# Two decoder layers on one core: a longer lag in the last FFN's second pass, the context's scale chain over TensorE, ternary weights one per step, context maxima in the cross attention

## The chip, the cores and the metric

One core of a Trainium2 chip runs the whole program. The metric is the device time in microseconds from start to end of one execution; lower is better. The core has TensorE (matrix products, called PE in the profile, its weight loads PEld), VectorE (DVE), ScalarE (ACT), GpSimd (POOL) and SyncE (SP), which issues the DMAs.

## The reference

x is 128 sequences of 64 tokens of 128 features (8192 tokens); a context has 64 positions of 96 features for each sequence. Six blocks follow one another, each `x = x + block(layernorm(x))`:

1. self attention with 16 heads of 8 and a relative bias added after the softmax, then a layernorm of its output;
2. cross attention on the context, 16 heads of 8;
3. a "shrink" FFN: 128 to 64 features, each of these through 16 ReLU units of its own, back to 128;
4. causal self attention with ALiBi slopes;
5. a fused attention whose linear layers are "bitnet": `w_scale = mean|W|`, weights `sign(W) * (|W| > 0.5 w_scale)` (ternary), `i_scale = max|x| / 127`, input `round(x / i_scale)`, product times `w_scale * i_scale`. The context passes two such layers in a row (d2v, img), each of which needs the maximum over the whole of its input; two attention rounds follow, then a 256 to 512 layer with ReLU (f1) and a 512 to 128 layer (f2);
6. a mixture of 16 experts (top 2) with two shared ones.

## The kernel before

The tokens are 64 tiles of 128 (two sequences each), or 16 groups of 512. x stays in SBUF throughout. Each stage is a block in which every engine runs its own program of the steps `s`; the piece of work of tile t with lag k is issued in step t + k, so the programs of all engines are software pipelines. An engine runs its instructions in the order of this text, and waits on semaphores.

**Blocks 1 and 2** are one call of `attention` with 128 tiles: 64 of block 1, then 64 of block 2. In step s TensorE computes `score(s)` (L256), turns the exponents' input of tile s-1 (`turn_p`, L280), mixes tile s-2 (`mix`, L304), turns and projects tiles s-3 and s-4 (L323, L327), and then does one of four front pieces (turn, keys, queries, values; L216, L230, L221, L240), one in each of four steps. VectorE computes in step s the statistics of tile s-5 (L558), the row maxima (L510) and the difference (L513) of tile s, the update of x (L533), and the division (L523, L525). `score(s+1)` waits for L513 of tile s.

**Block 3** is `shrink_ffn`: 25 steps, a group each. VectorE in a step: `copy_gT` (L971), `update` (L976, L979), `copy_sT` and `split` (L953 to L966), `copy_ht` (L948), and then `beside(s)`, which holds work for block 5: the absolute sums of the weights (L983), the maximum of each of the 16 pieces of the loaded context (`ctx_max`, L1016, steps 2 to 17), a reduction over partitions by two TensorE transposes and a row on VectorE (`over_row`, L988, L990; TensorE L880, L884, with a wait in `across_read`) at W_AT = 12 for the weights and at C_AT = 19 for the context, and the ternary weights (L1008, L1011), two a step in steps 14 to 17.

**Block 4** is `attention` again with 64 tiles, and beside it the context's two bitnet layers, called the chain: in pass n a piece i of 512 tokens is rounded on ScalarE in step i + 24n (L485), clipped on GpSimd (L756), multiplied on TensorE with lag 3 (L271), moved by ScalarE (L491), and its maximum taken by VectorE with lag 4 (L537); pass 2 rounds the result, and VectorE takes averages with lag 4 (L541). Between the passes VectorE reduces the 16 maxima to one per partition in step 20 + 24n (L634), GpSimd reduces over partitions (`partition_all_reduce`, L760), and `ctx_scale` three steps later works out the scales (L549).

**Block 5** has short stages; the last is `bit_ffn`, whose second pass starts at L1509. A group of 512 tokens is four quarters c of 128 hidden units. For each TensorE computes `hidden(g, c)` (two matmuls of 512 columns, L1509, L1510) into one of four PSUM banks; ScalarE applies the ReLU (L1546); VectorE quantises quarters 1 to 3 (L1556) and GpSimd quarter 0 (L1587); `down(g, j)` (L1519 and four of L1521) for the 128 tokens j needs all four quarters of its group, and two PSUM banks hold its output. `update` (L1561) adds that to x, `stats` (L1567) takes the statistics. TensorE's order is hidden(g, c), down(g-1, c) for c = 0 to 3, which is a lag of four quarters. `down(g, 0)` waits for `update(g-2)`.

**Block 6** is `experts`: in step s TensorE computes gate and up products of group s in five parts (L1656, L1657), turns the routing weights of a pair of groups at the first part of each even group (`turn_comb`, L1650), then `down` of group s-1 (L1664) and the turn and router product of later groups (L1633, L1642). Routing on VectorE is `shift` (L1735, L1737), then `exps` on ScalarE (L1696), then `route` (L1741 to L1757). ScalarE runs `exps` after `copy_ht` (L1692) of the same step.

Of the kernel before, what the change touches and what calls it, by code (L numbers as in the profile page):

```python
# [11 lines left out]
P = 128  # L12
# [95 lines left out]
def attention(nc, sb, ps, sem, layers, loaded=None, d=None):  # L108
# [34 lines left out]
    s_call, s_cs, s_av = S("c_allmax"), S("c_scaled"), S("c_averaged")  # L143
# [5 lines left out]
    FIRST, LAST, CHAIN, BIAS_AT = -1, 12 if causal else 6, NG + 8, 20  # L149
# [7 lines left out]
    def chunk(s, lag):  # L157


        for n in range(3):  # L160
            i = s - lag - CHAIN * n
            if causal and 0 <= i < NG:
                return n, i
        return None, None

    def scaled(s):
        return s // CHAIN if causal and s >= 0 and s % CHAIN == NG + 4 and s // CHAIN < 2 else None
# [33 lines left out]
    with nc.Block() as block:  # L201
        @block.tensor
        def _(pe):
# [39 lines left out]
            def score(t):  # L243
# [14 lines left out]
                if causal:  # L258
                    for r in range(4):
                        mm = pe.matmul(ps[r][:, 0:256], lhsT=sb["row_of"][:], rhs=sb["alibi"][:, 256 * r:256 * r + 256],  # L260
                                       start=False, stop=True)
                mm.then_inc(s_sc, 1)
# [242 lines left out]
        def _(dve):  # L505
            def shift(t):
                dve.wait_ge(s_sc, t + 1)
                after(dve, s_pt, t - 1)
# [30 lines left out]

            def ctx_average(i):  # L540
# [6 lines left out]
            def ctx_scale(n):  # L547
                dve.wait_ge(s_call, n + 1)
                dve.tensor_scalar(sb["isc"][:], sb["amaxall"][:], 1e-8, 1.0 / 127.0, ALU.max, ALU.mult).then_inc(s_cs, 1)  # L549
# [41 lines left out]
            def program(s):  # L591
# [32 lines left out]
                if t is not None:  # L624
                    finish(t)
                n, i = chunk(s, 4)
# [4 lines left out]
                n = scaled(s)  # L631
# [3 lines left out]
                n = scaled(s - 3)  # L635
# [17 lines left out]
            if paired:  # L653
                dve.memset(sb["eps_o"][:], 1e-3).then_inc(s_eps, 1)
# [3 lines left out]
        def _(pool):  # L658
# [89 lines left out]
            def quantise_ctx(s):  # L748
# [8 lines left out]
                n = scaled(s)  # L757
                if n is not None:
                    pool.wait_ge(s_cm, (NG + 1) * (n + 1))
                    pool.partition_all_reduce(sb["amaxall"][:], sb["amax"][:], P, bass.bass_isa.ReduceOp.max).then_inc(s_call, 1)  # L760
# [7 lines left out]
            for s in range(4 * NG - 10, NT):  # L768
                quantise_ctx(s)
# [25 lines left out]
def shrink_ffn(nc, sb, ps, sem):  # L795
# [17 lines left out]
    LAST, W_AT, C_AT = 9, 12, 19  # L813
# [8 lines left out]
    with nc.Block() as block:  # L822
        @block.tensor
        def _(pe):
# [48 lines left out]
            def across(s):  # L873
                for n, (first, width, src) in enumerate(((W_AT, len(WS), sb["wsum"]), (C_AT, 1, sb["amax"]))):
                    if s == first:
                        pe.wait_ge(s_sum, len(WS))
                        if n:
                            pe.wait_ge(s_cmax, NG + 1)
# [59 lines left out]
        def _(dve):  # L938
# [76 lines left out]
            def ctx_max(i):  # L1015
                dve.tensor_reduce(out=sb["stat"][0:CTX, i:i + 1], in_=sb["G1"][0:CTX, 512 * i:512 * i + 512], axis=AX.X,  # L1016
                                  op=ALU.max, apply_absolute_value=True).then_inc(s_cmax, 1)

# [8 lines left out]
            def beside(s):  # L1027
                if s == 1:
                    dve.memset(sb["wsum"][:], 0.0)
                    dve.memset(sb["roundc"][:], ROUND)  # L1030
                    dve.memset(sb["stat"][:], 0.0).then_inc(s_zero, 1)
# [3 lines left out]
                if 2 <= s < 2 + NG:  # L1035
                    ctx_max(s - 2)
# [4 lines left out]
                if W_AT + 2 <= s < W_AT + 6:  # L1041
                    for i in range(2 * (s - W_AT - 2), min(2 * (s - W_AT - 1), len(names))):
                        ternary(i, names[i])
                if s == C_AT - 1:
                    dve.wait_ge(s_cmax, NG)
# [371 lines left out]
def bit_ffn(nc, sb, ps, sem, fused, qx):  # L1417
# [77 lines left out]
    LAST = 3  # L1495
# [8 lines left out]
    with nc.Block() as block:  # L1504
        @block.tensor
        def _(pe):
# [19 lines left out]
            def program(s):  # L1526
                new, old = at(s, 0), at(s, 1)
                for c in range(NC):
                    if new is not None:
                        hidden(new, c)  # L1530
                    if old is not None:
                        down(old, c)
# [17 lines left out]
        def _(dve):  # L1550
# [18 lines left out]
            def program(s):  # L1569
                for lag, do in ((3, stats), (2, update), (0, quantise)):  # L1570
# [20 lines left out]
def experts(nc, sb, ps, sem, out, scratch):  # L1591
# [29 lines left out]
    with nc.Block() as block:  # L1621
# [67 lines left out]
        def _(act):  # L1689
# [19 lines left out]
            for s in range(-1, NG):  # L1709
                g = group(s, 0)  # L1710
                for c in range(NC):
                    if g is not None:
                        silu(g, c)
                    if g is not None and g % 2 == 0 and c == (2 if g == 0 else 0):
                        copy_comb(g // 2)
                for n in range(NG):
                    if turned_at(n) == s:
                        copy_ht(n)
                for q in range(NQ):
                    if shifted_at(q) == s:  # L1720
# [427 lines left out]
```

## Time and profile before

| | |
|---|---|
| runs | 1499.22, 1504.85, 1508.99 us (median 1504.85) |
| profiled execution | 1503.69 us, span in its trace 1501.9 us, mean granted clock 0.961 |
| busy | PE 90%, PEld 60%, DVE 78%, ACT 55%, POOL 38% |
| blocks 1 and 2 | up to about 543 us |
| block 3 | about 547 to 689 us |
| block 4 | about 692 to 1010 us |
| block 5 | about 1011 to 1245 us; second pass from 1180.0 us |
| block 6 | about 1246 us to the end |

Times within the trace are microseconds from the start of the span. A row of the timeline gives start, length, engine, line, and in brackets how long the engine had been idle and which instruction it was released by. "The granted clock" is TensorE's, as a share of 2.4 GHz; 0.50 is 1.2 GHz. Instructions on one engine overlap a little, so the cost of one in a queue is the distance of two starts.

### The profile page before, as it was taken

What the parts mean: (1) busy time and instruction counts of PE and PEld (TensorE: products, weight loads), DVE (VectorE), ACT (ScalarE), POOL (GpSimd) and SP (SyncE); (2) the same over time, 40 slices, a digit from 0 to 9 for tenths busy, and PEclk for the clock granted to TensorE, in tenths of its full rate; (3) what the DMA queues carried; (4) which work ended last, traced back from release to release, by engine and by line L of the source; (5) the groups of instructions that cost most, each with busy time, mean ns of one, the idle gap of its engine ahead of it and who ended that gap; (6) DMA issues with size and microseconds to landing.
All of it is one profiled execution on the core that took longest, in us unless ns stands there. A gap on an engine that the chain in (4) does not pass through costs nothing. (4 is left out here: it accounts for less than half of the span.)

```text
span 1501.9 us, 44997 instructions
## 1 busy us (share of the span) xinstructions
PE 1347.3 (90%) x18399; PEld 902.0 (60%) x18454; DVE 1173.6 (78%) x2473; ACT 827.1 (55%) x1338; POOL 572.9 (38%) x651
## 2 busy tenths in 40 slices
PE   4999999999999979987999999976885577899998
PEld 1777777677777743333777777753661244566665
DVE  5788888988888878985888888976898775566564
ACT  1566766675555437763775775635873473333331
POOL 1355566633223038703653654520457113221100
PEclk9999999999999979999999999967997898999999
DMA  6112201110110000000100000000000002224433
GB/s 258 21 20 60 64 19 21 20 21 18 20 20 17 16 1 2 1 1 5 20 16 16 17 17 17 16 2 1 3 4 1 0 2 58 59 72 101 115 73 100
DMA packets 25531, 49.27 MB, mean 33 GB/s; under 512 B 7408, under 2 KB 8432, under 8 KB 24688
## 3 DMA queue, kind: packets, MB, share of 16 engines
q1 hardware_dynamic: 25328, 46.40, 12.7%
q8 instruction: 148, 2.42, 0.7%
q14 instruction: 55, 0.45, 0.1%
HBM read 29.59 MB, written 4.72 MB: 23 GB/s over the span
## 5 line engine op out<-in xcount | busy, mean ns | idle before, releaser
L510 DVE TENSOR_REDUCE sb_ring<-banks 128x16 f32<-128x1024 f32 x192 | 234.1, 1219 | 54.5 <-PE banks L256 35.1
L414 ACT ACTIVATE sb_ring<-banks 128x1024 f32<-128x1024 f32 x192 | 196.5, 1024 | 139.9 <-PE banks L280 136.6
L513 DVE TENSOR_TENSOR sb_ring<-banks,sb_ring 128x1024 f32<-128x1024 f32 x192 | 235.1, 1224 | 6.6
L304 PE MATMUL banks<-sb_ring 128*64 128x18 f32 x6144 | 215.2, 213 | 2.6 <-DVE sb_ring L525 2.6
L304 PEld LDWEIGHTS banks<-sb_ring 128*64 128x64 f32 x6144 | 196.8, 139 | 32.9 <-issue 32.7
L280 PE MATMUL banks<-sb_pack_first,sb_ring 128*128 128x128 f32 x1536 | 209.7, 280 | 3.3 <-ACT sb_ring L408 1.8
L280 PEld LDWEIGHTS banks<-sb_pack_first,sb_ring 128*128 128x128 f32 x1536 | 171.5, 142 | 52.0 <-issue 49.2
L672 POOL TENSOR_SCALAR sb_ring<-sb_x,sb_mean,sb_rstd 128x128 f32<-128x128 f32 x120 | 94.8, 794 | 214.8 <-PE banks L216 214.8
L256 PE MATMUL banks<-sb_G,sb_ring 32*64 32x256 f32 x3072 | 133.0, 402 | 6.9 <-DVE sb_ring L513 4.9
L756 POOL TENSOR_SCALAR sb_G<-sb_G 128x512 bf16<-128x512 f32 (+1 forms) x48 | 92.1, 1918 | 70.0 <-ACT sb_G L485 68.3
L1707 ACT ACTIVATE sb_ring<-banks 128x512 f32<-128x512 f32 x80 | 47.8, 597 | 127.5 <-PE banks L1656 127.5
L926 ACT ACTIVATE sb_G<-banks,sb_pack_rest 128x512 f32<-128x512 f32 x128 | 88.7, 779 | 40.4 <-PE banks L851 39.0
L1771 DVE TENSOR_TENSOR sb_G<-banks,sb_ring 128x512 f32<-128x512 f32 x80 | 55.2, 691 | 58.6 <-PE banks L1657 32.4
L256 PEld LDWEIGHTS banks<-sb_G,sb_ring 32*64 32x64 f32 x3072 | 45.2, 130 | 90.4 <-issue 54.9
L1806 POOL TENSOR_SCALAR sb_ring<-sb_x,sb_mean,sb_rstd 128x128 f32<-128x128 f32 x56 | 45.1, 818 | 123.4 <-PE banks L1633 123.4
L1656 PE MATMUL banks<-sb_G,sb_pack_rest 128*128 128x512 f32 x160 | 84.8, 612 | 0.8 <-DVE sb_G L1771 0.8
L1071 POOL TENSOR_SCALAR sb_ring<-sb_x,sb_mean,sb_rstd 128x128 f32<-128x128 f32 x56 | 55.3, 998 | 76.6 <-PE banks L834 76.6
L1657 PE MATMUL banks<-sb_G,sb_pack_rest 128*128 128x512 f32 x160 | 83.0, 601 | 0.0
L408 ACT ACTIVATE sb_ring<-banks 64x512 f32<-64x512 f32 x96 | 60.8, 633 | 31.3 <-PE banks L240 29.4
L1664 PE MATMUL banks<-sb_pack_rest,sb_G 128*128 128x128 f32 x640 | 74.2, 274 | 2.6 <-DVE sb_G L1764 2.6
L533 DVE TENSOR_TENSOR sb_x<-banks,sb_x 128x128 f32<-128x128 f32 x128 | 37.2, 291 | 49.6 <-ACT sb_ring L419 39.1
L1664 PEld LDWEIGHTS banks<-sb_pack_rest,sb_G 128*128 128x128 f32 x640 | 73.0, 192 | 4.7 <-DVE sb_G L1764 2.8
(284 smaller groups left out, 2641.8 us busy)
## 6 DMA issues: line engine op xcount, KB each, us to landing
sb_G<-scratch_comb SPq DMA_DIRECT2D x64, 256.0 KB, 5.5
sb_G<-sb_ring SPq DMA_DIRECT2D x736, 16.0 KB
sb_x<-in_x SPq DMA_DIRECT2D x8, 512.0 KB, 7.4
out_x<-sb_x SPq DMA_DIRECT2D x8, 512.0 KB
sb_G<-in_ctxT SPq DMA_DIRECT2D x4, 768.0 KB, 5.5
sb_G<-in_pack_early SPq DMA_DIRECT2D x1, 2688.0 KB, 15.9
sb_pack_rest<-in_pack_rest SPq DMA_DIRECT2D x1, 2399.5 KB, 21.1
scratch_comb<-sb_ring SPq DMA_DIRECT2D x8, 64.0 KB, 1.5
```

The lines of the kernel that those rows point to most:

```text
L256: mm = pe.matmul(ps[r][64 * b:64 * b + 64, 0:256], lhsT=qT[h, g % 2, n:n + 64], rhs=km[h, g % 2, :, n:n + 64], start=True, stop=not causal)
L280: mm = pe.transpose(ps[4 + c // 4][:, P * (c % 4):P * (c % 4) + P], sx[:, t % 2, P * c:P * c + P], sb["ident"][:])
L304: mm = pe.matmul(OB[h, 2 * VW * c:2 * VW * c + 2 * VW], lhsT=pt[:, t % 2, P * c + 64 * b:P * c + 64 * b + 64], rhs=vb[:, g % 2, j, b, c, : ...
L414: act.activation(pt[:, t % 2, :].rearrange("p (g n) -> p g n", g=2), sb["banks"][:, 4:6, :], ACT.Exp).then_inc(s_exp, 1)
L510: dve.tensor_reduce(out=nmx[:, t % 2, :].rearrange("p (g h) -> p g h", g=4), in_=scores, axis=AX.X, op=ALU.max).then_inc(s_max, 1)
L513: dve.tensor_tensor(heads(sx[:, t % 2, :]), scores, nmx[:, t % 2, :].rearrange("p (g h) -> p g h", g=4) .unsqueeze(3).to_broadcast([P, 4, ...
L672: ins = pool.tensor_scalar(xn[:, t % 4, :], x[:, u, :], mean[:, u:u + 1], rstd[:, u:u + 1], ALU.subtract, ALU.mult)
L756: pool.tensor_scalar(out, rnd[0:rows, i % 2, :], ROUND, 127.0, ALU.subtract, ALU.min).then_inc(s_cq, 1)
L926: act.activation(hid[:, g % 2, c, :], EB[c % 4][:, :], ACT.Relu, bias=sb["b_1"][:, c:c + 1], scale=sb["w_1"][:, c:c + 1]).then_inc(s_hid, 1)
L1656: pe.matmul(ps[a][:, :], lhsT=sb["w_gate"][:, c, :], rhs=hT[:, tokens(g)], start=True, stop=True).then_inc(s_gate, 1)
L1657: pe.matmul(ps[a + 1][:, :], lhsT=sb["w_up"][:, c, :], rhs=hT[:, tokens(g)], start=True, stop=True).then_inc(s_up, 1)
L1664: mm = pe.matmul(DB[g % 2][:, P * j:P * j + P], lhsT=hid[:, g % 2, c, P * j:P * j + P], rhs=sb["w_down"][:, c, :], start=(c == 0), stop=(c ...
```

## The change

It has five parts. (a) The second pass of `bit_ffn` issues `down` six quarters behind `hidden` instead of four; VectorE's update and statistics both take lag 3, ahead of quantising. (b) In `experts` ScalarE's `exps(1)` stands ahead of the two `copy_ht` of step 1. (c) In `shrink_ffn` the 16 context maxima are gone, one weight is made ternary in each of steps 14 to 20, and the context's reduction over partitions is at steps 15 and 16. (d) The context maxima are taken in the cross attention, in steps 72, 75, ..., 117, behind `finish`. (e) In the causal attention the chain begins four steps later (BEGIN), so its pass 2 ends four steps later, and its reduction over partitions goes by two TensorE transposes within `score` and a row reduction and a copy within `shift`, in place of GpSimd's `partition_all_reduce`.

```diff
 def attention(...)
-    s_call, s_cs, s_av = S("c_allmax"), S("c_scaled"), S("c_averaged")
+    s_cs, s_av = S("c_scaled"), S("c_averaged")
+    s_cone, s_cspread = S("c_row_done"), S("c_spread")
+    ROW, COL = ps[0][0:1, 256:256 + P], ps[0][:, 256:257]
-    FIRST, LAST, CHAIN, BIAS_AT = -1, 12 if causal else 6, NG + 8, 20
+    FIRST, LAST, BEGIN, CHAIN, BIAS_AT = -1, 12 if causal else 6, 4, NG + 8, 20
 def chunk(s, lag):
-            i = s - lag - CHAIN * n
+            i = s - lag - BEGIN - CHAIN * n
-    def scaled(s):
-        return s // CHAIN if causal and s >= 0 and s % CHAIN == NG + 4 and s // CHAIN < 2 else None
+    def scaled(s, lag):
+        n, r = divmod(s - lag - BEGIN, CHAIN)
+        return n if causal and r == NG + 4 and 0 <= n < 2 else None
 def score(t):                                   # TensorE, after the scores of the tile
+                n = scaled(t, 1)
+                if n is not None:
+                    pe.wait_ge(s_cm, (NG + 1) * (n + 1))
+                    mm = pe.transpose(ROW, sb["amax"][:], sb["ident"][:])
+                n = scaled(t, 2)
+                if n is not None:
+                    pe.wait_ge(s_cspread, n + 1)
+                    mm = pe.transpose(COL, sb["amax_row"][0:1, :], sb["ident"][0:1, 0:1])
                 mm.then_inc(s_sc, 1)
 def shift(t):                                   # VectorE
                 dve.wait_ge(s_sc, t + 1)
+                n = scaled(t, 1)
+                if n is not None:
+                    dve.tensor_reduce(out=sb["amaxall"][0:1, :], in_=ROW, axis=AX.X, op=ALU.max).then_inc(s_cone, 1)
+                    dve.wait_ge(s_cone, n + 1)
+                    dve.tensor_copy(sb["amax_row"][0:1, :], sb["amaxall"][0:1, 0:1].to_broadcast([1, P])).then_inc(s_cspread, 1)
+                n = scaled(t, 2)
+                if n is not None:
+                    dve.tensor_scalar(sb["isc"][:], COL, 1e-8, 1.0 / 127.0, ALU.max, ALU.mult).then_inc(s_cs, 1)
+            def ctx_loaded_max(i):
+                if i == 0:
+                    dve.wait_ge(s_ctx, 64)
+                dve.tensor_reduce(out=sb["stat"][0:CTX, i:i + 1], in_=sb["G1"][0:CTX, tokens(i)], axis=AX.X, op=ALU.max,
+                                  apply_absolute_value=True)
 def ctx_scale(n):
-                dve.wait_ge(s_call, n + 1)
-                dve.tensor_scalar(sb["isc"][:], sb["amaxall"][:], 1e-8, 1.0 / 127.0, ALU.max, ALU.mult).then_inc(s_cs, 1)
 def program(s):                                 # VectorE, after finish(s - 2)
+                if paired and s >= NP + 8 and (s - NP - 8) % 3 == 0 and (s - NP - 8) // 3 < NG:
+                    ctx_loaded_max((s - NP - 8) // 3)
-                n = scaled(s)
+                n = scaled(s, 0)
                 if n is not None:
                     dve.wait_ge(s_cm, (NG + 1) * n + NG)
                     dve.tensor_reduce(out=sb["amax"][:], in_=sb["stat"][:], axis=AX.X, op=ALU.max).then_inc(s_cm, 1)
-                n = scaled(s - 3)
+                n = scaled(s, 2)
                 if n is not None:
                     ctx_scale(n)
             if paired:
+                dve.memset(sb["stat"][:], 0.0)
 def quantise_ctx(s):                            # GpSimd
-                n = scaled(s)
-                if n is not None:
-                    pool.wait_ge(s_cm, (NG + 1) * (n + 1))
-                    pool.partition_all_reduce(sb["amaxall"][:], sb["amax"][:], P, bass.bass_isa.ReduceOp.max).then_inc(s_call, 1)
-            for s in range(4 * NG - 10, NT):
+            for s in range(4 * NG - 10, NT + BEGIN + 4):
                 quantise_ctx(s)
 def shrink_ffn(...)
-    LAST, W_AT, C_AT = 9, 12, 19
+    LAST, W_AT, C_AT = 9, 12, 15
-                            pe.wait_ge(s_cmax, NG + 1)
+                            pe.wait_ge(s_cmax, 1)
 def beside(s):
-                if 2 <= s < 2 + NG:
-                    ctx_max(s - 2)
-                if W_AT + 2 <= s < W_AT + 6:
-                    for i in range(2 * (s - W_AT - 2), min(2 * (s - W_AT - 1), len(names))):
-                        ternary(i, names[i])
+                if W_AT + 2 <= s < W_AT + 2 + len(names):
+                    ternary(s - W_AT - 2, names[s - W_AT - 2])
                 if s == C_AT - 1:
-                    dve.wait_ge(s_cmax, NG)
 def bit_ffn(...)                                # second pass
-    LAST = 3
+    LAST, BEHIND = 4, 6
-                new, old = at(s, 0), at(s, 1)
                 for c in range(NC):
-                    if new is not None:
-                        hidden(new, c)
-                    if old is not None:
-                        down(old, c)
+                    new, old = NC * s + c, NC * s + c - BEHIND
+                    if new < NC * NG:
+                        hidden(new // NC, new % NC)
+                    if 0 <= old < NC * NG:
+                        down(old // NC, old % NC)
-                for lag, do in ((3, stats), (2, update), (0, quantise)):
+                for lag, do in ((3, update), (3, stats), (0, quantise)):
 def experts(...)                                # ScalarE
+                if s == 1:
+                    exps(1)
                 for n in range(NG):
                     if turned_at(n) == s:
                         copy_ht(n)
                 for q in range(NQ):
-                    if shifted_at(q) == s:
+                    if shifted_at(q) == s and s != 1:
                         exps(q)
```

## Rows read from the trace of the kernel before

**Rows 1.** Busy time in stretches (us from:to; length; engine busy (instructions); granted clock; DMA share; GB/s).

```profile
300.00:540.00 240.00, 235.51 (x4114) 174.58 (x4107) 203.58 (x381) 132.36 (x207) 59.36 (x81) 1.00 0.09 18
1180.00:1245.00 65.00, 49.78 (x441) 29.81 (x448) 46.44 (x128) 46.72 (x64) 11.07 (x16) 0.97 0.00 1
```

**Rows 2.** Timeline of TensorE, second pass (start, us, instruction, [idle before <-releaser]).

```profile
1233.61 0.22 PE L1519 MATMUL banks<-sb_ring 128*128 128x128 bf16 x1 [0.73 <-issue]
...
1235.31 0.38 PE L1509 MATMUL banks<-sb_G,sb_t_f 128*128 128x512 bf16 x1
...
1236.02 0.38 PE L1509 MATMUL banks<-sb_G,sb_t_f 128*128 128x512 bf16 x1
...
1237.34 0.22 PE L1519 MATMUL banks<-sb_ring 128*128 128x128 bf16 x1 [0.73 <-issue]
```

**Rows 3.** Timeline of ScalarE and VectorE, second pass.

```profile
1234.52 2.91 ACT L1546 ACTIVATE sb_ring<-banks,sb_pack_rest,sb_osc_img 128x512 f32<-128x512 f32 x4 [0.82 <-PE banks L1510]
...
1236.75 0.49 DVE L1556 TENSOR_SCALAR sb_ring<-sb_ring,sb_inv 128x512 bf16<-128x512 f32 x1 [0.22 <-ACT sb_ring L1546]
1237.15 0.87 DVE L1567 BATCH_NORM_STATS2 sb_st<-sb_x 128x6 f32<-128x128 f32 x4
1237.93 0.74 DVE L1561 SCALAR_TENSOR_TENSOR sb_x<-banks,sb_osc,sb_x 128x512 f32<-128x512 f32 x1
```

**Rows 4.** Timeline of the experts' second step: TensorE, ScalarE, VectorE.

```profile
1293.38 0.48 PE L1650 MATMUL banks<-sb_pack_first,sb_ring 128*128 128x128 f32 x1 [3.15 <-DVE sb_ring L1757]
...
1296.83 1.02 PE L1656 MATMUL banks<-sb_G,sb_pack_rest 128*128 128x512 f32 x2
...
1298.54 1.02 PE L1656 MATMUL banks<-sb_G,sb_pack_rest 128*128 128x512 f32 x2
...
1287.32 1.28 ACT L1696 ACT_TABLE_LOAD   x1
...
1281.51 0.29 DVE L1737 TENSOR_TENSOR sb_ring<-banks,sb_ring 128x128 f32<-128x128 f32 x1
1288.96 0.28 DVE L1741 TENSOR_REDUCE sb_ring<-sb_ring 128x8 f32<-128x128 f32 x1 [7.15 <-ACT sb_ring L1696]
```

**Rows 5.** Timeline of TensorE in the shrink FFN: one transposition, and instructions that waited.

```profile
619.37 0.27 PE L880 MATMUL banks<-sb_pack_first,sb_wsum 128*7 128x128 f32 x1
...
621.03 1.16 PE L869 MATMUL banks<-sb_pack_rest,sb_ring 128*128 128x128 f32 x8 [0.40 <-DVE sb_q_one L988]
...
629.53 1.16 PE L869 MATMUL banks<-sb_pack_rest,sb_ring 128*128 128x128 f32 x8 [0.62 <-DVE sb_wscale L997]
...
642.01 1.06 PE L860 MATMUL banks<-sb_G,sb_pack_rest 128*32 128x512 f32 x8 [1.67 <-ACT sb_G L926]
...
658.89 1.06 PE L860 MATMUL banks<-sb_G,sb_pack_rest 128*32 128x512 f32 x8 [2.13 <-DVE sb_ring L971]
```

**Rows 6.** Timeline of VectorE in the shrink FFN.

```profile
639.71 1.11 DVE L1008 TENSOR_SCALAR sb_G<-sb_G,sb_wnthr 128x128 f32<-128x128 f32 x1
...
646.91 0.67 DVE L1016 TENSOR_REDUCE sb_stat<-sb_G 96x1 f32<-96x512 f32 x1
647.50 0.27 DVE L1008 TENSOR_SCALAR sb_G<-sb_G,sb_wnthr 128x128 f32<-128x128 f32 x1
```

**Rows 7.** Causal attention: ScalarE and TensorE at its start, VectorE at its end, one stretch of TensorE.

```profile
708.65 0.80 ACT L485 ACTIVATE sb_G<-sb_G,sb_roundc,sb_inv 96x512 f32<-96x512 f32 x1
...
710.07 1.15 PE L240 MATMUL banks<-sb_pack_rest,sb_ring 128*64 128x64 f32 x32 [1.52 <-ACT sb_ring L382]
...
1008.17 0.68 DVE L541 TENSOR_REDUCE sb_avg<-sb_G 128x8 f32<-128x512 f32 x1
...
985.00:990.00 5.00, 5.00 (x62) 0.60 0.00 0
```

**Rows 8.** Timeline of the cross attention, VectorE and TensorE.

```profile
405.46 1.23 DVE L513 TENSOR_TENSOR sb_ring<-banks,sb_ring 128x1024 f32<-128x1024 f32 x1
...
407.32 0.69 PE L256 MATMUL banks<-sb_G,sb_ring 32*64 32x256 f32 x16
```

More of the change, by code:

```diff
@@ L1013, in ternary @@
                                          op0=ALU.is_gt, op1=ALU.subtract).then_inc(s_lt, 1)
-            def ctx_max(i):
-                dve.tensor_reduce(out=sb["stat"][0:CTX, i:i + 1], in_=sb["G1"][0:CTX, 512 * i:512 * i + 512], axis=AX.X,
-                                  op=ALU.max, apply_absolute_value=True).then_inc(s_cmax, 1)
             def ctx_scale():
@@ L1029, in beside @@
                     dve.memset(sb["wsum"][:], 0.0)
-                    dve.memset(sb["roundc"][:], ROUND)
-                    dve.memset(sb["stat"][:], 0.0).then_inc(s_zero, 1)
+                    dve.memset(sb["roundc"][:], ROUND).then_inc(s_zero, 1)
                     dve.wait_ge(s_zero, 1)
```

## The prediction

> **What bounds the kernel now.** I read the stretches by stage first, then the timelines around each changed line. In the attentions TensorE is the bound: 235.51 us busy in 240 at a full clock, VectorE 203.58 [rows 1]. So work put on VectorE there is free only if it fits between a difference (L513) and the score behind it, and work on TensorE counts in full. In the second pass nothing is full: of 65 us TensorE is busy 49.8, VectorE 46.4, ScalarE 46.7 [rows 1]. That is a loop of waits, not an engine, and such a loop is what a longer lag can change. The shrink FFN and the experts are TensorE's too, with single waits that can be counted [rows 4, 5].
>
> All is reckoned against the profiled execution, 1503.69 us, which is 1.16 below the median of the runs shown.
>
> **(a) The second pass.** `down(g, 0)` starts at 1233.61 and again at 1237.34: a period of 3.73 us [rows 2]. Four quarters of `hidden` and `down` cost 1236.02 - 1235.31 = 0.71 each [rows 2], so 2.84; ScalarE's four ReLUs take 2.91 and are idle 0.82 ahead of them [rows 3]: 2.91 + 0.82 = 3.73 is the whole period. TensorE stands before `down(g, 0)` because the fourth quarter of group g is only then computed, passed through the ReLU and quantised. Six quarters of lag put two quarters of `hidden` into that gap. What ends last then? ScalarE needs 2.91 a group. VectorE's queue is three quantisations, an update and four statistics; with a quantisation at 1237.15 - 1236.75 = 0.40, statistics at 1237.93 - 1237.15 = 0.78 and an update at 0.74 [rows 3] that is 2.7. A second loop is new: with two banks for the output, `down(g, 0)` needs `update(g-2)`, which is now queued behind `quantise(.., 3)` of the step before. That loop is quantise 0.40, update 0.74, `down` 0.22, `hidden` 0.71, a ReLU of 2.91 / 4 = 0.73, together 2.80, and some 0.15 for the hand-overs: 2.95. I take 2.93. From the first group to the sixteenth are fifteen periods: 15 x (3.73 - 2.93) = 12.0 less. At the end the statistics of a group before stand ahead of the last update, 0.78 more; at the start `hidden` of the second group gets ahead of the first `down`, which I take to give as much back. Bounds: ScalarE alone, 15 x 0.82 = 12.3, and with TensorE's 2.84 as period 13.4; at the low end the queue takes back half, 6.0.
>
> **(b) The experts' first routing.** `shift` is done by 1281.80, but `route` starts at 1288.96, after 7.15 us idle: `exps(1)` with its table load stands behind two `copy_ht` on ScalarE [rows 4]. `turn_comb` then waits 3.15 on `route`'s last line, and the clock falls behind it: from 1293.38 to 1296.83 are 3.45, for a transposition of about 0.27 and two parts that take 1298.54 - 1296.83 = 1.71 once the clock is back, so 1.47 more [rows 4]. With `exps` right behind `shift`: table load 1.28 and 0.31 for the exponents, `route` 4.4 as now (1288.96 to 1293.38), done by 1287.8, while `turn_comb` is due at 1293.38 - 3.15 = 1290.23 [rows 4]. No wait, and so no fall. Gain 3.15 + 1.47 + 0.1 = 4.7. What pays: `copy_ht(4)` comes some 1.6 us later, by the table load and the exponents; the rest of TensorE's second step stands ahead of the product that reads it, and I take it as covered. If it isn't, up to 1.6 come back. Bounds: 3.15 if the clock falls nevertheless (1.5 if the copy isn't covered either), 5.2 if `copy_ht(5)`, freed of the exponents behind it, also helps.
>
> **(c) The shrink FFN.** Four waits of TensorE are VectorE's or come by way of it: 0.40, 0.62, 1.67, 2.13 = 4.82 [rows 5]. A maximum costs 647.50 - 646.91 = 0.59 of VectorE's queue [rows 6]; without it and with one ternary weight a step instead of two (1.11 for one of its two operations at 639.71 [rows 6]) VectorE is early by more than each wait, the second by 0.03 less. So 4.8 goes. Back come the context's own reduction and scale, now at steps 15 and 16 behind a ternary weight: their like are the waits of 0.40 and 0.62 at steps 12 and 13 [rows 5], less what the missing maximum gives, and I put 0.3 and 0.4. Their two transpositions only move. The large weights f1 and f2 fall in steps 19 and 20, where `expand` runs out and VectorE waits for TensorE. Net -4.1. Bounds: -5.3, all waits gone, to -2.5, if the two new waits are 1.67 and 0.62 like those of the old ternary steps. The maxima taken out of the other steps gain nothing, as TensorE does not wait there.
>
> **(d) The cross attention.** Sixteen maxima of 0.59 [rows 6], one in each third step. At the step shown, L513 starts at 405.46 and the next score at 407.32, with L513 of 1.23: 0.63 to spare [rows 8]; the update that follows had been idle 0.24 us, for ScalarE. The maximum stands between `finish` and the row maxima (L510), so it pushes L513 by what VectorE was not idle anyway. The 0.63 just holds the 0.59; in a step with a shorter front piece it holds about half. A loss is made up a step later, when the other pieces have slack. I take 0.5 in sum. Bounds: 0 to 16 x 0.59 = 9.4, every maximum uncovered.
>
> **(e) The causal attention.** At its start TensorE waits 1.52 for ScalarE's L382, which stands behind the first rounding, L485, 0.80 long, of which some 0.1 overlaps the next [rows 7]. The chain's later start takes this out: -0.7. At the end four averages, like the one at 1008.17 [rows 7], had stood beside tiles whose updates VectorE waits for; four steps later they stand behind the last tile's statistics, each 0.6 on a tail that is VectorE's alone: +2.4. The last conversion is not new. The four transpositions are on the bound engine; one such is 0.27 long [rows 5], less 0.1 of overlap: +0.7. Taking GpSimd's reduction away gains nothing, since VectorE's L549 never stood waiting on it. Net +2.4. Bounds: 0, if the tail has room for the averages, to +4.
>
> One thing here isn't in the sum. From 985 to 990 TensorE is busy 5.00 of 5.00 us at a clock of 0.60 [rows 7]: a slow stretch that began behind waits on L513 and lasts some 15 us, at a net cost near 4. The Trainium skill, "TensorE: Matmul & The Clock Gate", section "HAM oscillation", says that gaps in TensorE's work bring its clock down, so that the next burst begins slow. The trace agrees at 1293.38, and the page speaks against (d) and (e), which can only add gaps to an attention. The averages of the steps near 985 remain, so I take the stretch as staying.
>
> **Sum:** -12.0 - 4.7 - 4.1 + 0.5 + 2.4 = -17.9: 1485.8 by the profiled execution, 1487.0 by the median. I predict 1486.
>
> **Rivals.**
> 1. *The second pass gets half.* The new loop over two output banks, or VectorE's queue in which an update that waits holds up quantising, gives a period near 3.33 instead of 2.93. For: VectorE's 2.7 of 2.93 leaves it no room, and its order puts a waiting instruction ahead of the quantisations. Against: each term of the loop was measured. 15 x 0.4 = 6 back: 1492. Chance 0.18.
> 2. *The clock in the causal attention changes.* Shifted work moves the slow stretch away or makes a second: 4 either way, 1482 or 1490. Chance 0.15.
> 3. *More is gained.* Second pass at TensorE's 2.84, the tail of (e) covered: -1.4 and -2.4: 1482.5. Chance 0.12.
> 4. *The maxima are uncovered.* TensorE waits nearly 0.59 in each of the sixteen steps: +8.9, 1495. For: the half that a short front piece covers. Against: 36 us of 240 are idle on VectorE [rows 1]. Chance 0.08.
> 5. *Slower than before.* The same uncovered waits also bring the clock down as near 985. At half speed 10 us of work cost 5 more. It decides if the waits pass about 1.2 us in a step; five such falls are 25, with 8.9 for the waits: 1486 + 34 = 1520. Against: no step of the stretch shown had a clock below 1.00 [rows 1]. Chance 0.03.
> 6. *The change doesn't do what it says* in (b) or (c): `exps` waits for something else, or the new waits replace the old. Half of 8.8 is lost: 1490.5. Chance 0.06.
>
> **The numbers.** 0.38 is left for the forecast, 1484 to 1489. The range, 1479 to 1497, runs from rivals 2 and 3 together with a larger gain in (c) up past rival 4, and leaves out rival 5 and pairs of losses. About 1% is what a measurement can tell from no change, so faster is below 1489.8. Below it lie the forecast, rival 3, two thirds of rival 2 and a few of rival 6: 0.62. Above lie rivals 1 and 4 and the rest: 0.34 within 1%. Slower by over 1% is rival 5 and what I don't see: 0.04.
>
> **What would show it.** In the profile after: a period of 2.93 between two L1519 that open a group, with ScalarE's idle time ahead of its ReLUs under 0.1; no wait of L1650 on L1757 in the experts' second step and full-clock parts behind it; no wait over 0.5 in the shrink FFN in steps 12 to 17; waits of L256 on L513 in the cross attention no longer in steps 72, 75, ... than in others; four L541 behind the last L558. A second-pass period over 3.3, or a granted clock under 0.95 in a stretch of the cross attention, would make the prediction wrong.

## The result and the profile after

The changed kernel takes 1489.91 us (median of 5 runs, 1484.74 to 1491.03) against 1504.85. The ratio is 0.9906, 95% interval 0.9883 to 0.9929: 14.2 us less by the ratio, with 10.7 to 17.6 as ends. Its profiled execution has a span of 1488.1 us, 13.8 less than the 1501.9 before. The summary lines of its page, busy time by engine and TensorE's granted clock in 40 slices:

```profile
PE 1346.6 (90%) x18403; PEld 903.0 (61%) x18458; DVE 1170.7 (79%) x2477; ACT 826.5 (56%) x1338; POOL 571.9 (38%) x649
...
PEclk9999999999999989999999999977997798999999
```

A slice is 37.2 us. The clock is down at the end of the causal attention and the start of block 5 (slices from 967 to 1042), in block 5 up to the start of its second pass (1116 to 1190) and at the start of the experts. These places decide below which differences are the program's and which are not.

Every stage opens with the same products on L81 (merging statistics), so the distances of their starts give a table by stage, in us. "Other kernels" are the experiments whose code in that stage is the one of before, or the one of the changed kernel:

| stage | before | after | other kernels, code as before | other kernels, code as after |
|---|---|---|---|---|
| blocks 1 and 2 | 525.5 | 524.5 | 523.1 to 525.8 | 522.8 to 526.6 |
| shrink FFN | 145.9 | 140.2 | 143.9 to 146.0 | 140.2 to 141.2 |
| causal attention | 322.1 | 328.2 | 320.0 to 325.8 | 325.0 to 327.3 |
| block 5 to the second pass | 168.4 | 168.9 | 168.0 to 169.3 | (the code is one) |
| second pass | 65.8 | 55.0 | 65.8 to 65.9 | 55.0 to 55.7 |
| experts | 256.2 | 252.7 | 257.5 to 260.6 | 252.7 to 257.4 |

The same code takes up to 6 us more or less in the causal attention and 5 in the experts. So the difference of two profiled executions is no measure of a part worth 3 us. A finer ruler is needed: the distance between two instructions that occur once a step, in a stretch where every kernel shows the full clock. In the causal attention that is the difference of the scores (L513, L534 after); here is the time it takes over steps of that stage:

| kernel | 0-2 | 2-8 | 8-20 | 20-32 | 32-44 | 44-56 | 56-60 | 60-63 | last product to next stage |
|---|---|---|---|---|---|---|---|---|---|
| before | 11.71 | 27.11 | 56.59 | 54.19 | 56.58 | 52.78 | 17.81 | 15.44 | 4.69 |
| after | 11.03 | 26.57 | 56.62 | 54.57 | 56.62 | 54.31 | 18.54 | 15.89 | 7.49 |
| (e) alone | 11.03 | 25.91 | 56.62 | 54.58 | 56.61 | 54.32 | 17.80 | 15.45 | 7.49 |
| (e) alone, chain from 0 | 13.16 | 27.10 | 56.58 | 54.61 | 56.58 | 53.19 | 17.80 | 15.93 | 5.12 |
| after, chain from 0 | 11.74 | 27.10 | 56.59 | 54.60 | 56.59 | 53.18 | 17.80 | 13.48 | 5.12 |

The columns between step 8 and step 56 repeat to 0.1 us; they are the program's. The ends don't repeat.

**The second pass.** Timeline of TensorE in the changed kernel, the first product of four `down`s running; then VectorE's last quantisation of a group and the update behind it (the rows that answer to [rows 2, 3]):

```profile
1206.50 0.22 PE L1534 MATMUL banks<-sb_ring 128*128 128x128 bf16 x1
...
1207.21 0.22 PE L1534 MATMUL banks<-sb_ring 128*128 128x128 bf16 x1
...
1208.63 0.22 PE L1534 MATMUL banks<-sb_ring 128*128 128x128 bf16 x1
...
1209.52 0.22 PE L1534 MATMUL banks<-sb_ring 128*128 128x128 bf16 x1
...
1208.22 0.49 DVE L1571 TENSOR_SCALAR sb_ring<-sb_ring,sb_inv 128x512 bf16<-128x512 f32 x1 [0.18 <-ACT sb_ring L1561]
1208.62 0.75 DVE L1576 SCALAR_TENSOR_TENSOR sb_x<-banks,sb_osc,sb_x 128x512 f32<-128x512 f32 x1
```

The period is 1209.52 - 1206.50 = 3.02 (3.73 before). Within a group the `down`s stand 0.71 apart, but 0.89 lie between the last of a group and the first of the next: that one starts 0.15 behind the end of the update (1208.62 + 0.75), for whose bank it waits.

**The experts.** ScalarE and TensorE in the second step, changed kernel (answers to [rows 4]):

```profile
1269.88 1.28 ACT L1711 ACT_TABLE_LOAD   x1
1271.44 0.31 ACT L1711 ACTIVATE sb_ring<-sb_ring 128x128 f32<-128x128 f32 x1 [0.28 <-DVE sb_ring L1754]
...
1278.82 1.02 PE L1672 MATMUL banks<-sb_G,sb_pack_rest 128*128 128x512 f32 x2
1279.67 0.27 PE L1665 MATMUL banks<-sb_pack_first,sb_ring 128*128 128x128 f32 x1
1279.78 1.02 PE L1671 MATMUL banks<-sb_G,sb_pack_rest 128*128 128x512 f32 x2
1280.64 1.02 PE L1672 MATMUL banks<-sb_G,sb_pack_rest 128*128 128x512 f32 x2
```

The exponents now stand behind the shift alone, the turn of the routing weights (L1665) waits for nothing, and the parts behind it keep the full clock (1279.78 to 1280.64 is 0.86).

**The shrink FFN.** The waits of TensorE on VectorE and ScalarE in its stretch, changed kernel (us in total, times, longest), but for one of 0.2 us:

```profile
PE banks L875 <- ACT sb_G L950: 2.3, 5, 0.5
PE banks L893 <- DVE sb_x L1000: 1.9, 2, 1.0
PE banks L858 <- DVE sb_ring L965: 1.5, 1, 1.5
PE banks L875 <- DVE sb_G L990: 1.4, 1, 1.4
PE banks L884 <- DVE sb_ring L995: 1.0, 1, 1.0
PE banks L858 <- DVE sb_ring L972: 0.9, 1, 0.9
```

Most of what is left lies at the fill and the end of the pipeline. The four waits of [rows 5] are gone. On the context's reduction TensorE now waits only 0.14 (at 642.57). But one wait on ScalarE stands where the kernel before had the one of 2.13, in step 17:

```profile
655.28 0.82 PE L875 MATMUL banks<-sb_G 64*128 64x512 bf16 x6 [0.51 <-ACT sb_G L950]
```

### The profile page after: what moved, and what is told of

The parts are those of the page before. It is cut to its first block and busy times, and to the rows that moved or that the text cites. A ratio compares the mean times of both kernels' runs of the same rounds, so it can differ in the third digit from the quotient of the medians.

```text
span 1488.1 us, 44995 instructions
## 1 busy us (share of the span) xinstructions
PE 1346.6 (90%) x18403; PEld 903.0 (61%) x18458; DVE 1170.7 (79%) x2477; ACT 826.5 (56%) x1338; POOL 571.9 (38%) x649
## 5 line engine op out<-in xcount | busy, mean ns | idle before, releaser
L534 DVE TENSOR_TENSOR sb_ring<-banks,sb_ring 128x1024 f32<-128x1024 f32 x192 | 235.1, 1224 | 6.6
L432 ACT ACTIVATE sb_ring<-banks 128x128 f32<-128x128 f32 x128 | 35.4, 277 | 70.3 <-PE banks L340 69.7
## 6 DMA issues: line engine op xcount, KB each, us to landing
sb_G<-in_pack_early SPq DMA_DIRECT2D x1, 2688.0 KB, 16.3
```

Of the source, the lines that this page charges most:

```text
L534: dve.tensor_tensor(heads(sx[:, t % 2, :]), scores, nmx[:, t % 2, :].rearrange("p (g h) -> p g h", g=4) .unsqueeze(3).to_broadcast([P, 4, ...
```

## The experiments

**1. Part (a) alone.** The kernel before with `LAST, BEHIND = 4, 6`, its order on TensorE and VectorE's new order.

> The kernel before with part (a) alone: the second pass six quarters behind, with VectorE's new order. By the step account (what the changed kernel's trace lost between the first hidden and the end of the pass) it gives 10.7 us: about 1494, period of the pass 3.01. If the gain in the changed kernel owed something to a clock that other parts kept up, it gives clearly less than 9.

1493.03 us (1492.11 to 1494.88), ratio 0.991 (0.9882 to 0.9938). The pass takes 55.73 us, its period is 3.01. So (a) is worth 10.0 to 10.7 us wherever it stands, and is by far the largest part.

**2. Parts (c) and (d) alone.**

> The kernel before with parts (c) and (d): maxima in the cross attention, one ternary weight a step. Step account: the shrink FFN 5.1 to 5.7 us shorter, the cross attention 0.7 longer, net -5, about 1500. If the cover in the cross attention is thin on another path as well, the sixteen maxima cost up to 9 and the two cancel.

1502.29 us, ratio 0.9968 (0.9953 to 0.9983). The 64 distances between the differences (L513) of the cross attention, from the last one of block 1 on, add up to 252.10 us, as in the changed kernel (252.08), against 251.46 before: (d) costs 0.64. The shrink FFN's 16 products on L840 show where (c) gains: its last five distances were 8.23, 8.50, 9.26, 7.75, 9.14 and are 7.77, 7.91, 7.65, 7.98, 7.86, which is 3.71 less, and behind them 0.49 more goes (27.13 to the next stage, 27.62 where the clock there was alike). So (c) is 4.2; the 5.7 of the two profiles was 1.5 too much. The mean length of the stage is 145.35 over the seven kernels without (c) and 140.69 over the seven with it, 4.7 less.

**3. Part (e) alone.**

> The kernel before with part (e) alone. First theory: the causal attention gets 3 to 5 us longer (1508 to 1510): 0.4 for each pair of transpositions, 2.8 for averages at the end, and the gain of 1.2 at the start is given back where pass 2 of the chain now ends four steps later. Second theory: the 6.1 us that the stage lost in the changed kernel are mostly the clock's; then the stage here differs from that by some us either way, while the tail behind the last product still grows by 2.8.

1510.61 us, ratio 1.0026 (1.0001 to 1.005). In the table of steps it differs from before by -0.68, -1.20, +0.03, +0.39, +0.03, +1.54, 0, 0 and +2.80: together 2.9. The program of this stage is the changed kernel's, which stands 0.66 higher in steps 2 to 8, 0.74 in 56 to 60 and 0.44 in 60 to 63, and began 1.3 later. Both theories hold a share: 2.9 of the 6.1 show in this kernel, the other 3.2 are not shown to be the program's. By the mean length of the stage (322.4 over the six kernels without (e), 326.6 over the four with the program of (e)) it is 4.2.

**4. Part (e) with the chain from step 0.** `BEGIN` is 0 instead of 4.

> The kernel before with the transpositions of (e) but the chain beginning at step 0 as before. First theory: only the transpositions cost, 0.8 us in all, and the tail is that of before (3.9 us from the last product to the next stage), so 1505 to 1506, and 3 below the kernel with (e) whole. If removing GpSimd's reduction helped, the stage is shorter than before.

1506.34 us, ratio 1.0006 (0.9986 to 1.0025). Steps 20 to 32 and 44 to 56 hold the two pairs of transpositions: 54.61 - 54.19 and 53.19 - 52.78, 0.42 and 0.41. That is their price, and taking GpSimd's reduction away won nothing back. The later start is then worth -0.68 - 1.20 in steps 0 to 8, +1.13 in steps 44 to 56 and 7.49 - 5.12 = +2.37 at the end: it costs 1.6. The ratios of experiments 3 and 4 differ by 0.0020, or 3.0 us; intervals as wide as theirs don't tell that from 1.6. Rows of TensorE, the last product of the stage and the first of the next, first in the changed kernel and then in this one:

```profile
1003.92 0.77 PE L340 MATMUL banks<-sb_pack_rest,sb_ring 128*128 128x128 f32 x2 [0.94 <-DVE sb_x L554]
...
1011.41 1.01 PE L81 MATMUL banks<-sb_pack_first 128*128 128x512 bf16 x2 [6.73 <-PEq L1873]
```

```profile
1007.37 0.77 PE L340 MATMUL banks<-sb_pack_rest,sb_ring 128*128 128x128 f32 x2 [0.95 <-DVE sb_x L554]
...
1012.49 2.72 PE L81 MATMUL banks<-sb_pack_first 128*128 128x512 bf16 x6 [4.36 <-PEq L1871]
```

**5. Part (b) alone.**

> The kernel before with part (b) alone. Step account: from the first to the third turn of routing weights 4.9 us less (3.3 in the first interval, 1.6 in the second), nothing else changes. If the gain came from the second pass's higher pace ahead of it (a clock that had not fallen), the wait of 3.15 goes but the slow parts behind it stay, and 3.2 is all.

1502.32 us (one run). The first two turns of the routing weights are 28.09 us apart and the next two 28.88, where the kernel before has 29.71 and 30.49 and the changed one 26.40 and 28.88. The 1.6 of the second distance is gone as expected; of the first, 1.7 stayed. Its rows show why:

```profile
1268.74 1.06 PE L1642 MATMUL banks<-sb_pack_rest,sb_G 128*128 128x16 f32 x8 [0.69 <-ACT sb_G L1692]
...
1270.98 1.07 PE L1642 MATMUL banks<-sb_pack_rest,sb_G 128*128 128x16 f32 x8 [0.69 <-ACT sb_G L1692]
1271.89 2.06 PE L1656 MATMUL banks<-sb_G,sb_pack_rest 128*128 128x512 f32 x2
1273.74 1.81 PE L1657 MATMUL banks<-sb_G,sb_pack_rest 128*128 128x512 f32 x2
1275.38 1.02 PE L1656 MATMUL banks<-sb_G,sb_pack_rest 128*128 128x512 f32 x2
```

Behind two waits of 0.69 the clock fell for two parts, ahead of the place that (b) mends. The changed kernel has the same two waits and no fall. So (b) takes the wait of 3.15 and the fall behind it, 4.9 in all at this place; an independent fall before it can hide 1.7 of that.

The last product of the stage gives part of it back. Its rows in the kernel before, in this one and in the changed one:

```profile
1492.83 4.73 PE L1664 MATMUL banks<-sb_pack_rest,sb_G 128*128 128x128 f32 x40 [2.59 <-DVE sb_G L1764]
```

```profile
1489.83 6.36 PE L1664 MATMUL banks<-sb_pack_rest,sb_G 128*128 128x128 f32 x40 [2.58 <-DVE sb_G L1766]
```

```profile
1477.51 6.28 PE L1679 MATMUL banks<-sb_pack_rest,sb_G 128*128 128x128 f32 x40 [2.58 <-DVE sb_G L1781]
```

The code and the wait ahead of it are the same; the granted clock over the product was 1.00 in the first, 0.73 and 0.74 in the other two. All seven profiled kernels with (b) have 6.28 to 6.36 here; of the seven without it six have 4.73 and one (experiment 8) 6.13. So the longer end goes with (b), and over the whole stage (b) is worth 3.3 rather than 4.9; why the clock falls there is not shown. The means of the stage say the same: 258.3 us over the seven kernels without (b), 255.2 over the seven with it.

**6. Five quarters.**

```
-    LAST, BEHIND = 4, 6        (part (a) alone, as in 1)
+    LAST, BEHIND = 4, 5
```

> The kernel before with part (a), but TensorE five quarters behind instead of six; VectorE's order as in (a). Loop theory: in the kernel before the period is the latency from hidden(g, 3) to down(g, 0), 2.03, plus the 1.70 from there to hidden(g+1, 3). One quarter less in between makes it 2.03 + 0.99 = 3.02, so the sixth quarter gives nothing: 3.02 against the 3.01 measured with six. If six were needed, the period here is clearly above 3.1.

1506.2 us (one run), and the period is 3.73: the expectation missed, and but for 0.7 at the first group nothing is gained. TensorE's rows name the wait, and VectorE's the instruction waited for:

```profile
1206.56 0.22 PE L1519 MATMUL banks<-sb_ring 128*128 128x128 bf16 x1 [0.72 <-DVE sb_x L1561]
...
1210.29 0.22 PE L1519 MATMUL banks<-sb_ring 128*128 128x128 bf16 x1 [0.72 <-DVE sb_x L1561]
...
1208.99 0.48 DVE L1556 TENSOR_SCALAR sb_ring<-sb_ring,sb_inv 128x512 bf16<-128x512 f32 x1 [0.23 <-ACT sb_ring L1546]
1209.40 0.74 DVE L1561 SCALAR_TENSOR_TENSOR sb_x<-banks,sb_osc,sb_x 128x512 f32<-128x512 f32 x1
```

I had reckoned with the quantisation's latency alone, though the loop over two output banks was in the prediction. That loop holds the period: `down(g, 0)`, the quarters up to `hidden(g+1, 3)`, ReLU, quantisation, the update queued behind it, and the next `down`. Each quarter of lag takes one `hidden` with its `down` out of it: 3.73 - 3.01 = 0.72, and one such pair is 0.71.

**7. Three banks, six quarters.** In the changed kernel:

```
-    HB, OB = ps[0:4], ps[4:6]
+    HB, OB = ps[0:4], ps[4:7]
-                    after(pe, s_x, g - 1)      # and OB[g % 2] in down and update
+                    after(pe, s_x, g - 2)      # and OB[g % 3]
```

> The changed kernel with three PSUM banks for the output of down in the second pass instead of two, so that down(g, 0) waits for update(g-3). Loop theory: the period 3.01 is the loop over two banks; with three it falls to what ScalarE's ReLUs allow, 2.91, and TensorE's wait of 0.17 before a group's first down goes: 15 x 0.1 = 1.5 us less in the pass. If ScalarE or VectorE was the bound at 3.01 already, the period stays.

The period is 2.84, the whole pass 52.67 us instead of 55.02. The loop theory holds, and the bound expected behind it was wrong: TensorE's four quarters of 0.71, not 2.91. TensorE (the first two rows are neighbouring `down`s, the third is four behind the first), ScalarE and VectorE:

```profile
1206.81 0.22 PE L1534 MATMUL banks<-sb_ring 128*128 128x128 bf16 x1
...
1207.52 0.22 PE L1534 MATMUL banks<-sb_ring 128*128 128x128 bf16 x1
...
1209.65 0.22 PE L1534 MATMUL banks<-sb_ring 128*128 128x128 bf16 x1
...
1205.59 12.15 ACT L1561 ACTIVATE sb_ring<-banks,sb_pack_rest,sb_osc_img 128x512 f32<-128x512 f32 x17
...
1210.50 1.36 DVE L1571 TENSOR_SCALAR sb_ring<-sb_ring,sb_inv 128x512 bf16<-128x512 f32 x3
1211.78 0.74 DVE L1576 SCALAR_TENSOR_TENSOR sb_x<-banks,sb_osc,sb_x 128x512 f32<-128x512 f32 x1
```

Every `down` is 0.71 behind the last, and 17 ReLUs run without a gap in 12.15, 0.71 each. So TensorE and ScalarE are both full here, and which of them holds the 0.71 alone is not shown. A row "x4, 2.91" [rows 3] holds the overlap of its last instruction; at a distance of 0.71 four of them cost 2.84 of the queue. The whole kernel gained nothing from it: 1490.72 us (1485.03 to 1492.27), ratio 0.9915 (0.9891 to 0.994). The pass gave 2.4, and the experts took 257.4 us, 4.7 more than in the changed kernel. The stretches of 20 us behind the opening of the experts, first in the changed kernel, then in this one (busy times, then granted clock, DMA share, GB/s):

```profile
1235.37:1255.37 20.00, 16.36 (x48) 8.40 (x49) 10.58 (x38) 8.24 (x12) 6.29 (x8) 0.75 0.01 4
1255.37:1275.37 20.00, 18.63 (x98) 12.39 (x96) 10.98 (x27) 6.85 (x11) 9.45 (x12) 1.00 0.47 106
```

```profile
1231.65:1251.65 20.00, 17.04 (x45) 9.22 (x46) 10.54 (x38) 7.65 (x11) 6.26 (x8) 0.60 0.00 0
1251.65:1271.65 20.00, 18.63 (x59) 10.12 (x58) 7.37 (x12) 6.28 (x10) 6.71 (x9) 0.83 0.48 109
```

The code is the same in both; the clock was at its lower level for longer. It is not shown that the third bank causes this: experiment 9, with two banks, has 0.57 and 0.91 in the same stretches.

**8. Three banks, five quarters.** Experiment 6 with the edit of 7.

> The kernel before with part (a), five quarters behind, and three output banks. With two banks the period was 3.73, and TensorE waited 0.72 for the update. Loop theory: with the third bank that wait goes, and what is left is the latency of the quantisation, 2.03 + 0.99 = 3.02. If another wait had kept it at 3.73, three banks change nothing.

1498.51 us (one run); the period is 3.02, as worked out. With the bank's loop away the quantisation's latency is the bound at five quarters, and at six that is gone as well.

**9. Each maximum twice.** A second `tensor_reduce` behind each of the sixteen, its result unused.

> The changed kernel with a second, unused maximum beside each of the sixteen in the cross attention. If a step's slack was just used up by the first (0.64 lost for sixteen), each second one costs nearly its 0.59: 64 tiles of the cross attention take some 6 to 9 us longer than in the changed kernel. If VectorE's idle time catches it within the next two steps, it costs under 2.

The 64 tiles take 257.20 us instead of 252.08: 5.12, or 0.32 for each second maximum where each first cost 0.04. The program's step has room for about one maximum and half of another. 1496.11 us (one run).

**10. Four averages later.** Those of steps 60 to 63 go behind those of steps 68 to 71.

> The changed kernel with four of the averages (those of steps 60 to 63 of the causal attention) put behind those of steps 68 to 71. Clock theory: waits on L534's difference in steps 60 to 63 fall from 1.3 to 1.45 to about 0.7, the clock stays up there, steps 56 to 63 take 2 to 4 us less, and the tail grows by 2.4: together 0 to 2 less. Rival: the waits come from the step's other work on VectorE, so the clock falls all the same and the kernel is about 1 to 2 us longer.

1488.83 us (1482.19 to 1494.77), ratio 0.9893 (0.9847 to 0.9938), not told apart from the changed kernel. The tail grew to 9.87 us, 2.38 more. TensorE's two long waits on the difference in these steps, in the changed kernel and in this one:

```profile
971.94 1.00 PE L261 MATMUL banks<-sb_G,sb_ring 32*64 32x256 f32 x16 [1.29 <-DVE sb_ring L534]
...
982.15 0.97 PE L261 MATMUL banks<-sb_G,sb_ring 32*64 32x256 f32 x16 [1.44 <-DVE sb_ring L534]
```

```profile
969.49 1.03 PE L261 MATMUL banks<-sb_G,sb_ring 32*64 32x256 f32 x16 [1.28 <-DVE sb_ring L534]
...
979.13 0.69 PE L261 MATMUL banks<-sb_G,sb_ring 32*64 32x256 f32 x16 [0.85 <-DVE sb_ring L534]
```

The first wait lies ahead of step 60, and the average in VectorE's queue before it was not moved; in the changed kernel that is

```profile
967.94 0.67 DVE L568 TENSOR_REDUCE sb_avg<-sb_G 128x8 f32<-128x512 f32 x1
```

Behind this wait the clock falls in both: the granted clock from 970 to 985 was 0.80 in the changed kernel and 0.73 here. In (e) alone, with the same program and the same wait of 1.29, it was 0.95; there it fell behind the next wait, of 1.19, and from 985 to 1000 it was 0.60 against 0.73 in the changed kernel. The second wait shrank by the 0.59 of an average and saved nothing: from 980 to 993 the clock here was 0.50. So the averages that were moved are not what the falls need, which fits the rival; whether those left in place bring the first one is not tested. What makes the clock fall behind one wait of 1.29 and not behind another stays open.

**11. The changed kernel with the chain from step 0.**

> The changed kernel with the chain in the causal attention beginning at step 0 instead of 4. From the step tables: 1.9 lost in steps 0 to 8, 1.1 gained in steps 44 to 56, 2.4 gained behind the last product: 1.6 us less, about 1488.3. If the later start is what keeps a wait off the first steps and the clock up, the loss is as large as the gain.

1485.17 us (1481.64 to 1488.12), ratio 0.9889 (0.9862 to 0.9917). Its tail is 5.12, and steps 0 to 8 and 44 to 56 stand as in experiment 4: 1.6 less by the steps, as expected. The median is 4.7 lower, and by the ratios, each to the kernel before measured beside it, it is 2.6; that more than 1.6 is the program's is not shown. Its profiled execution has 13.48 us in steps 60 to 63 where the changed kernel has 15.89.

**12. Chain from 0 and three banks.**

> Both: chain from step 0, three output banks. If the two gains add: 3.1 less than the changed kernel, about 1487, and the fastest of all.

1487.00 us (1485.20 to 1488.75), ratio 0.9897 (0.9879 to 0.9916). The pass takes 52.66 us and the tail 5.12, both as each alone, but the experts again 257.4. Both this and experiment 11 have a lower median than the changed kernel; the intervals overlap, so the order among the three is not settled.

## Why the prediction held, and where it was off

The time, 1489.9, lies 3.9 above the forecast and within the range. It also lies 0.1 above the 1489.8 below which the prediction called the kernel faster by 1%, so on the side to which it gave 0.34 and not 0.62; that the kernel is faster at all is clear, as the interval ends at 0.9929. By the parts, with the program's own share as the step distances give it:

| part | predicted | shown | by |
|---|---|---|---|
| (a) | -12.0 | -10.7 | pass 65.8 to 55.0 |
| (b) | -4.7 | -4.9 at the turns of weights (3.3 and 1.6), -3.3 with the last product | experiment 5 |
| (c) | -4.1 | -4.2 | experiment 2 |
| (d) | +0.5 | +0.64 | experiment 2 |
| (e) | +2.4 | +2.9 | experiment 3 |
| sum | -17.9 | -16.3, or -14.7 with the last product | |

**(a) was mis-sized.** The mechanism was right, and the loop over two output banks was named as the new limit. The step that failed is the 2.93: I took a value under the loop's own 2.95 because ScalarE's 2.91 seemed the next bound, and allowed 0.15 for all hand-overs. The loop's terms add up to 2.80 and the period is 3.01 to 3.02, so what lies beyond the terms, the hand-overs above all, is 0.21. The 2.91 was itself read too high: it holds the overlap of the last ReLU (experiment 7). Fifteen periods at 3.73 - 3.01 are 10.8. Rival 1, the half gain by the same loop, did not come: a quarter less lag would have brought all of it back.

**(b) held at its place, not over the stage.** The wait went, and the fall of the clock behind it. `copy_ht` coming later cost nothing. But the sum had no term for the end of the stage, where the last product takes 1.5 to 1.6 more in every kernel with (b).

**(c) held as a sum, not in its terms.** By the distances of experiment 2 the waits of 0.40, 0.62 and 1.67 gave 0.46, 0.59 and 1.61, but the one of 2.13 only 1.28: the context's second transposition came to that distance (0.14 of the queue), and behind the wait that is gone the one of 0.51 on ScalarE came out. The distance before, with the first transposition, is 0.23 longer. Of the waits of 0.3 and 0.4 that I put at steps 15 and 16 only 0.14 came. Behind the last of these steps 0.49 more goes, where the context's reduction had stood; the sum did not have that.

**(d) held.** One maximum just fits; experiment 9 shows how near the edge it stood.

**(e) came out near by offsetting errors**, 2.9 or, by the means of the stage, 4.2. The start gives 1.9, not 0.7, but 1.1 of it is given back in steps 44 to 56, which the sum did not have: a chain that starts four steps later fills four steps that had been free of it. The transpositions cost 0.83 (0.7 predicted), the tail 2.4 to 2.8 (2.4 predicted; 0.4 of it comes with experiment 4 too, so it isn't the averages').

**Rival 2, the clock.** It came in part, in the direction of a loss. Of the 13.8 between the two profiled executions and the 16.3 of the parts, the 2.5 make up as follows: 3.2 more in the causal attention, 1.5 more in the last product of the experts (6.28 us for what took 4.73), 0.9 more in block 5 and ahead of block 1, 1.6 less in block 1 and 1.5 less in the shrink FFN. The second of these goes with (b). Of the others, kernels with the same code show them or don't, so I put them down to no part.

A fall of the clock that comes more or less often with a part escapes the step distances. By the means of the stages (c) and (e) come to -4.7 and +4.2 and (b) to -3.1, and the five parts to -13.7, nearer to the 14.2 measured than -16.3 is. Where I read the rows, the slower kernels had the lower clock; not every difference was followed that far. The prediction took "4 either way" in one stage; the runs show such swings in the experts too.

The Trainium skill, "TensorE: Matmul & The Clock Gate", section "HAM oscillation", says that gaps in TensorE's work bring the clock down and the next burst starts slow: the trace agrees at 1271.89 of experiment 5, behind waits of 0.69 us, and at 971.94 of the changed kernel, behind one of 1.29. But it spoke against (d), and there no fall came: the cross attention keeps 1.00.

**The other rivals.** Rival 3 did not come: TensorE's 2.84 needed a third bank, and the tail of (e) was not covered. Rivals 4, 5 and 6 are refuted by the 0.64 of (d) and by the waits that are gone. The condition in rival 5, waits of about 1.2 us, does not decide by itself: the kernel before waits 1.28 us ahead of 976.20 and keeps the clock at 1.00 up to 985, and 1.19 ahead of 984.84 and has 0.50 from 986 to 999.

**The signs named beforehand.** A period of 2.93: no, 3.01. ScalarE's idle time under 0.1 a group: it is 1.5 us in the 47 from 1188 to 1235, about 0.1. No wait of L1650 (L1665 after): yes. No wait over 0.5 in steps 12 to 17 of the shrink FFN: missed by the 0.51 on ScalarE, though every wait on VectorE over 0.5 is gone. More waits in steps 72, 75, ...: 0.64 in sum. Four averages behind the last statistics: yes.

## What to carry to other kernels

A longer lag helps only until the next loop of waits, and each buffer of limited number makes such a loop: write every loop out, with the instruction queued ahead of the one waited for, and count the lag that each needs (here five quarters with two banks gave nothing, with three banks nearly all, and six with three banks reached TensorE's own pace). Work that is moved in a fixed pipeline is not gone: add what it frees at the old place and what it fills at the new one, over all steps. And size parts of a few us by distances between instructions that occur once a step at the full clock, not by the difference of two runs; then look through all the kernels, with the part and without, for places where the clock's falls go with it, as at the end of the experts here.

## What was not expected of the hardware

- The same code in the same stage took 320.0 to 325.8 us, and 252.7 to 257.4, by when TensorE's granted clock fell to its lower level of 1.2 GHz and came back. Behind waits of the same length it fell in one kernel and not in another: 1.29 us at 971.94 of the changed kernel with a fall at once, the same wait in (e) alone without one before the next wait.
- An edit early in the experts goes with a slower clock at their end, some 200 us later: the last product, behind the same wait of 2.6 us, took 6.28 to 6.36 us in all seven kernels with (b) and 4.73 in six of the seven without.
- A faster stage can leave the kernel no faster: 2.35 us less in the second pass of both kernels with three banks, and 4.7 more in the stage behind it each time. Whether the one brings the other is open.
- Taking a `partition_all_reduce` off GpSimd gained nothing: the steps around it cost 0.4 more, those of the two transpositions.
